# FFN gate/up stage: order of the raw weight load and the transposed store, scaling in two halves, sums on VectorE in place of GpSimd

### What does this kernel compute?

```python
def linear_dsv3(x, wq, w_scale):
    T, K = x.shape
    N = wq.shape[0]
    xq, xs = act_quant(x)
    xdq = (xq.reshape(T, K // BS, BS) * xs[:, :, None]).reshape(T, K)
    wdq = (wq.reshape(N // BS, BS, K // BS, BS) * w_scale[:, None, :, None]).reshape(N, K)
    return xdq @ wdq.T
...
g = linear_dsv3(xf, w1, w1_scale)     # xf: 1792 tokens x 1024, w1 and w3: 3584 x 1024
u = linear_dsv3(xf, w3, w3_scale)
h = jax.nn.silu(g) * u
y = linear_dsv3(h, w2, w2_scale)      # w2: 1024 x 3584
```

### What was edited?

The raw load of the next block is issued ahead of the store of `wT`; both wait for the same four transposes. ScalarE scales a raw block in two halves, after products 3 and 4, instead of at once after product 2, and VectorE transposes the quarters in the order of those halves, one after product 4, one after product 5, two after product 6. The four sums of the gated blocks (`Sh`) move from GpSimd to VectorE, after products 1 to 4 of the next block, in another order. The four sums of the second half's token blocks move from GpSimd to VectorE too, to places given by `T_AT`, and the last of them is written to `t2` in place of `b21`. GpSimd keeps only the sums for `w2`.

```diff
+                T_AT = {(NM - 4, 1): 0, (NM - 4, 2): 1, (NM - 2, 5): 2, (NM - 1, 2): 3}
...
@@ sync @@
                             if mi + 2 < NM:
+                                if mi + 3 < NM:
+                                    sp.wait_ge(wT_made, 4 * mi + 12)
+                                    load_raw(sp, mi + 3)
                                 store_wT(mi + 2)
-                                if mi + 3 < NM:
-                                    load_raw(sp, mi + 3)
...
@@ gpsimd @@
                         for mi in range(2 * NM):
-                            if mi >= 2 and mi % 2 == 0:
-                                hidden_sums(mi // 2 - 1)
-                            if mi == NM - 2:
-                                x_sums(1, False)
-                            if mi == NM - 1:
-                                x_sums(1, True)
                             if mi > NM and mi % 2 == 1:
                                 down_sums((mi - NM) // 2)
-                        hidden_sums(2 * NP - 1)
...
@@ scalar @@
-                        def scale_raw(mi):
+                        def scale_raw(mi, s):
                             p, m = mi // 2, mi % 2
                             act.wait_ge(raw_loaded, 64 * (mi + 1))
                             for a in range(2):
-                                for s in range(2):
-                                    part = raw[:, 4 * a:4 * a + 4, s * P:(s + 1) * P]
-                                    nc.scalar.activation(part, part, ACT.Copy,
-                                                         scale=sc13[:, m, 2 * p + a, s:s + 1]
-                                                         ).then_inc(raw_scaled, 1)
+                                part = raw[:, 4 * a:4 * a + 4, s * P:(s + 1) * P]
+                                nc.scalar.activation(part, part, ACT.Copy,
+                                                     scale=sc13[:, m, 2 * p + a, s:s + 1]
+                                                     ).then_inc(raw_scaled, 1)
...
-                                if i == 2 and mi + 2 < NM:
-                                    scale_raw(mi + 2)
-                                if i == 3 and mi >= NM and mi % 2 == 0:
+                                if i in (3, 4) and mi + 2 < NM:
+                                    scale_raw(mi + 2, i - 3)
+                                if i == 5 and mi >= NM and mi % 2 == 0:
                                     scale_raw2((mi - NM) // 2)
...
@@ vector @@
                         def make_wT(mi, n):
-                            r, s = n // 2, n % 2
+                            r, s = n % 2, n // 2
+                            if r == 0:
+                                dve.wait_ge(raw_scaled, 4 * mi + 2 * s + 2)
                             if n == 0:
-                                dve.wait_ge(raw_scaled, 4 * mi + 4)
...
+                        def hidden_sum(P_, k):
+                            h = hb[:, P_ % 2, :, 0:TB]
+                            left, right, op = ((h[:, H12, :], h[:, H22, :], ALU.add),
+                                               (h[:, H11, :], h[:, H12, :], ALU.subtract),
+                                               (Sh[:, 0, :], h[:, H11, :], ALU.subtract),
+                                               (h[:, H21, :], Sh[:, 1, :], ALU.subtract))[k]
+                            if k == 0:
+                                dve.wait_ge(h_done, 4 * P_ + 4)
+                                wait(dve, sh_stored, 64 * P_)
+                            if k >= 2:
+                                dve.wait_ge(Sh_made, 4 * P_ + k - (k == 2))
+                            nc.vector.tensor_tensor(Sh[:, (0, 2, 1, 3)[k], :], left, right, op
+                                                    ).then_inc(Sh_made, 1)
...
+                                if 1 <= i <= 4 and mi >= 2 and not up:
+                                    hidden_sum(mi // 2 - 1, i - 1)
+                                if (mi, i) in T_AT:
+                                    x_sums(1, T_AT[mi, i])
                                 if mi == NM - 1:
                                     split_x(1, i)
...
-                                if i >= 3 and mi + 2 < NM:
-                                    make_wT(mi + 2, i - 3)
+                                if i >= 4 and mi + 2 < NM:
+                                    for n in ((0,), (1,), (2, 3))[i - 4]:
+                                        make_wT(mi + 2, n)
```

More of the change, by code:

```diff
@@ L1167, in x_source @@
                     return (block_of(0, 0), t2(g), block_of(0, 1), t1[:, :, :],
-                            block_of(1, 0), block_of(1, 0), block_of(1, 1))[i]
+                            block_of(1, 0), t2(g), block_of(1, 1))[i]
                 def wait_wT(eng, mi):
@@ L1205, in store_h @@
                                              ).then_inc(h_stored[P_ % 2], 16)
-                            for k, i in enumerate((4, 1, 3, 6)):
-                                sp.wait_ge(Sh_made, 4 * P_ + k + 1)
+                            for n, (k, i) in enumerate(((0, 4), (2, 3), (1, 1), (3, 6))):
+                                sp.wait_ge(Sh_made, 4 * P_ + n + 1)
                                 sp.dma_start(h_scr[i, :, p, hcols(g)], Sh[:, k, :]
@@ L1214, in load_raw2 @@
                             else:
-                                sp.wait_ge(T_made, 8)
+                                sp.wait_ge(x_lo, 7 + 6)
                             cols = w2.rearrange("(c i) (p q n) -> p q i c n", i=BL, p=NP, q=Q4)
@@ L1259, in _ @@
                     def _(pool):
[L1260 to L1289, removed]
                         def down_sums(p):
@@ L1349, in split_x @@
                             if i in (1, 2, 3, 5):
-                                act.wait_ge(T_made, 4 * g + {1: 2, 2: 3, 3: 1, 5: 4}[i])
+                                act.wait_ge(T_made, 4 * g + {1: 3, 2: 2, 3: 1, 5: 4}[i])
                             if g:
@@ L1373, in _ @@
                         act.wait_ge(sc_placed, 3 * Q4)
-                        scale_raw(0)
+                        scale_raw(0, 0)
+                        scale_raw(0, 1)
                         for i in range(3):
@@ L1377, in _ @@
                             split_w(0, i)
-                        scale_raw(1)
+                        scale_raw(1, 0)
+                        scale_raw(1, 1)
                         for i in range(3, 7):
@@ L1458, in split_x, with x_sums @@
                             to_lo(XL[:, i, :, :], x_source(g, i), XH[:, i, :, :]).then_inc(x_lo, 1)
-                        def x_sums(n):
+                        def x_sums(g, n):
                             b11, b12, b21, b22 = (block_of(s, t) for s in range(2) for t in range(2))
[L1462 to L1465, removed]
+                            out, left, right = ((t1[:, :, :], b12, b11), (b12, b22, b12),
+                                                (t2(g), b22, t1[:, :, :]), (t2(g), b21, t2(g)))[n]
+                            if n in (1, 2, 3):
+                                dve.wait_ge(T_made, 4 * g + {1: 1, 2: 1, 3: 3}[n])
+                            if g:
+                                dve.wait_ge(x_loaded_, 16)
+                                if n == 2:
+                                    dve.wait_ge(wT_made, 4 * NM)
                             if n == 3:
-                                dve.wait_ge(T_made, 2)
-                                dve.wait_ge(x_lo, 5)
+                                dve.wait_ge(x_lo, 7 * g + 2)
                             nc.vector.tensor_tensor(out, left, right, ALU.subtract
@@ L1484, in _ @@
                         sums(0)
-                        x_sums(0)
+                        x_sums(0, 0)
                         split_x(0, 0)
                         split_w(0, 0)
-                        x_sums(1)
+                        x_sums(0, 1)
+                        x_sums(0, 2)
                         split_x(0, 1)
                         split_w(0, 1)
-                        x_sums(2)
                         split_x(0, 2)
                         split_w(0, 2)
+                        x_sums(0, 3)
                         for n in range(4):
@@ L1496, in _ @@
                         for i in range(3, 7):
-                            if i == 5:
-                                x_sums(3)
                             split_x(0, i)
@@ L1535, in _ @@
                                     hidden(P_, b, su[:, slot, :], i - 2)
-                                if i >= 3 and mi + 2 < NM:
-                                    make_wT(mi + 2, i - 3)
+                                if i >= 4 and mi + 2 < NM:
+                                    for n in ((0,), (1,), (2, 3))[i - 4]:
+                                        make_wT(mi + 2, n)
                                 if i < 4 and mi >= NM and up:
                                     make_w2T((mi - NM) // 2, i)
+                        for k in range(4):
```

(1 more changed line is left out.)

### What did one profiled run look like?

The page is one execution under the profiler, slowest core; times in us unless marked ns, Lnnn a source line. Parts: engine busy times, 40 slices in busy tenths (PEclk is TensorE's granted clock), DMA queues, the critical chain, the costliest instruction groups (busy, mean ns, idle before and its releaser), DMA issues. The chain is left out here.

```text
span 2663.8 us, 35356 instructions
## 1 busy us (share of the span) xinstructions
PE 2461.4 (92%) x12682; PEld 2098.8 (79%) x12682; DVE 1688.1 (63%) x2635; ACT 973.4 (37%) x1673; POOL 570.9 (21%) x309
## 2 busy tenths in 40 slices
PE   7998999999996996898898988899999968999999
PEld 6988878787872885787887877799999956888887
DVE  6425777777764444767767777888888844445442
ACT  3121544454444212443333333444443322222221
POOL 1000444545455000001101013233333310000000
PEclk9999999999997998899998988999999988999999
DMA  7535454545443544455555462666666666455552
GB/s 219 171 84 152 134 151 131 140 135 149 114 115 99 154 136 133 125 168 155 131 152 144 119 164 68 170 199 199 199 190 187 180 236 212 152 174 155 176 173 83
DMA packets 365224, 408.02 MB, mean 153 GB/s; under 512 B 125360, under 2 KB 323632, under 8 KB 356000
## 3 DMA queue, kind: packets, MB, share of 16 engines
q1 hardware_dynamic: 365088, 406.21, 53.9%
HBM read 252.99 MB, written 152.70 MB: 152 GB/s over the span
## 5 line engine op out<-in xcount | busy, mean ns | idle before, releaser
L84 PE MATMUL bank<-g_XH,g_WH 128*128 128x448 f32 x1568 | 595.1, 380 | 108.0 <-DVE g_su L1474 78.3
L85 PE MATMUL bank<-g_XL,g_WH 128*128 128x448 f32 x1568 | 591.0, 377 | 0.0
L86 PE MATMUL bank<-g_XH,g_WL 128*128 128x448 f32 x1568 | 590.1, 376 | 0.0
L84 PEld LDWEIGHTS bank<-g_XH,g_WH 128*128 128x128 f32 x1568 | 305.6, 195 | 145.5 <-DVE g_WL L90 116.5
L90 DVE TENSOR_TENSOR g_WL<-stash,g_WH 128x512 fp32r<-128x512 f32 x392 | 285.0, 727 | 175.7 <-ACT g_WH L1345 170.9
L1345 ACT ACTIVATE g_WH<-stash 128x512 fp32r<-128x512 f32 x392 | 235.8, 624 | 361.4 <-PE bank L86 142.5
L696 DVE TENSOR_REDUCE a_nm<-bank 112x1 f32<-112x375 f32 x512 | 264.9, 531 | 116.9 <-PE bank L831 113.4
L85 PEld LDWEIGHTS bank<-g_XL,g_WH 128*128 128x128 f32 x1568 | 305.9, 195 | 29.0
L86 PEld LDWEIGHTS bank<-g_XH,g_WL 128*128 128x128 f32 x1568 | 305.0, 194 | 30.1
L84 PE MATMUL bank<-d_BH,d_AH 128*128 128x512 f32 x686 | 269.1, 392 | 33.9 <-DVE d_AL L90 33.9
L800 ACT ACTIVATE a_pr<-bank 125x448 f32<-125x448 f32 x384 | 204.8, 545 | 207.0 <-PE bank L907 152.7
(11 more groups left out here) (136 smaller groups left out, 4255.8 us busy)
## 6 DMA issues: line engine op xcount, KB each, us to landing
stash<-h_scratch SPq DMA_DIRECT2D x49, 896.0 KB, 5.7
stash<-in_L_ffn_w SPq DMA_DIRECT2D x168, 256.0 KB, 6.8
weight_scratch<-stash SPq DMA_DIRECT2D x28, 1024.0 KB, 5.2
stash<-weight_scratch SPq DMA_DIRECT2D x28, 1024.0 KB, 7.2
h_scratch<-g_Sh SPq DMA_DIRECT2D x112, 224.0 KB, 3.3
down_scratch<-xT SPq DMA_DIRECT2D x98, 256.0 KB, 3.0
stash<-down_scratch SPq DMA_DIRECT2D x14, 1792.0 KB, 8.5
stash<-in_ctx SPq DMA_DIRECT2D x48, 500.0 KB
```

The source lines that it names most:

```text
L84: pe.matmul(acc, lh, rh, start=first, stop=False, skip_group_check=onto)
L85: pe.matmul(acc, lh, rl, start=False, stop=False, skip_group_check=onto)
L86: return pe.matmul(acc, ll, rh, start=False, stop=last, skip_group_check=onto)
```

### What were the times without the change?

| what | value |
|---|---|
| time, median of 3 runs (lowest to highest) | 2658.05 us (2654.51 to 2660.98) |
| the profiled execution: time, span | 2665.88 us, 2663.8 us |
| TensorE (PE) busy; granted clock over the span | 2461.4 us, 92%; 0.955 |
| VectorE (DVE), ScalarE (ACT), GpSimd (POOL) busy | 1688.1, 973.4, 570.9 us |
| first and last of the additions into `g_su` (the stage's extent) | 1086.1 and 2155.2 us |
| GpSimd's four gated sums, mean of one (28 times each) | 1.150, 1.301, 1.425, 1.540 us |
| GpSimd's four token sums for the second half (once each) | 4.408, 4.323, 4.414, 4.907 us |
| raw weight load: 168 DMAs of 256 KB, median from issue to landing | 6.8 us |
| store of `wT`: 28 DMAs of 1024 KB, median from issue to landing | 5.2 us |

### Faster or slower?

The edit saved 1.3% of the run time.

| | before | after |
|---|---|---|
| time, median of 4 runs (lowest to highest) | 2659.52 us (2654.51 to 2665.82) | 2626.57 us (2621.82 to 2630.39) |
| span of the profiled execution; granted clock | 2663.8 us; 0.955 | 2624.0 us; 0.969 |

The ratio after to before is 0.9874, 95% interval 0.9847 to 0.9901: faster by 33 us, less than half of what was forecast.

A forecast was written before the change was run, and what follows sets the result against it. TensorE should be the bound and was not quite, held back by the single raw buffer's loop. First half 56 us plus change of halves 15 us, 71 us, gave 2587 us; a higher clock made it 2582 us, range 2558 to 2618.

The forecast's parts named there:

- the first half's mechanism: First half: raw load behind the 1 MB store, ScalarE scales 10.1 us after its issue, VectorE stands still, TensorE runs dry.
- The step that failed: Second half: VectorE, 83% busy there, should still fit the gated sums, 4 times about 0.6 us in two blocks.
- The raw load's loop: First half, single raw buffer: earlier load and later scaling in halves give 17.7 us per block, 28 times 2.0 us, 56 us.
- The 5 us that the forecast took off for the clock at the end: Whole kernel: the stalls gone also leave the clock up, so 2582 us in place of 2587 us.
- the load would come 3 to 4 us earlier: First half: the raw load, issued ahead of the store, should land some 3 to 4 us earlier.
- The change of halves: Between the halves: four GpSimd sums of over 4 us become VectorE work of about 2.4 us each; 15 of 30 us return.
- about no more work: VectorE: gated sums cost 4 times about 0.6 us in two blocks, but its own sums are freed of GpSimd contention.
- The rival of the forecast: Both halves: VectorE falls behind by 1 us per block, load no earlier; 56 blocks end at about 2700 us; slower 0.04.
- The contention: VectorE: a sum of 512 columns took 1.63 us while GpSimd was adding, a split of the same width 0.69 us.

### Why was the prediction right and wrong?

The forecast was 2582 us; the kernel takes 2626.57 us, outside the range of 2558 to 2618 that was given. The direction and the first half's mechanism were right. The step that failed is the second half, which was put at no loss: it lost 62.5 us.

**Main cause.** The change makes two large moves of opposite sign. Issuing the raw load ahead of the 1 MB store of `wT` unlocks the first half: done alone on the kernel before, it took the time from 2665 to 2587 us. Moving the four gated sums from GpSimd to VectorE, after products 1 to 4, holds back the DMA queue in the second half: done alone, it took the time from 2665 to 2728 us. The queue's program stores these sums before it issues the next load of `wT`, so the load left 15.8 us after the gated blocks' store instead of 9.6, and ScalarE, VectorE and then TensorE waited for it. With the whole change kept and only that load issued ahead of the stores, the kernel took 2567 us; with the whole change kept and only the gated sums back on GpSimd, 2559 us.

**The raw load's loop: right, and mis-sized.** The forecast put 28 blocks at 2.0 us each, 56 us. The issue times of the raw loads, from the 2nd to the 27th, show 82.7 us over 25 blocks (524.2 to 441.6 us): 21.0 us per block became 17.7, 3.3 us each. The 17.7 was forecast; the term that was mis-sized is the base. It was put at 19.7 us per block, read from a single stretch of 100 us with 426 matmuls. The next stretch had 383, and four together give the rate:

```profile
1100.00:1500.00 400.00, 354.49 (x1625) 321.46 (x1624) 281.65 (x425) 150.24 (x264) 57.11 (x40) 0.93 0.56 149
```

1625 matmuls are 19.3 blocks of 84, 20.7 us each. After the change TensorE has no gap left in the same 400 us, with 1937 matmuls, 17.3 us per block:

```profile
1100.00:1500.00 400.00, 400.00 (x1937) 363.35 (x1936) 340.60 (x555) 189.02 (x322) 0.00 (x0) 1.00 0.60 177
```

The clock helped. At 4.84 matmuls per us the 312 that were missing before are 64 us. TensorE was idle for 45.5 of them; the other 19 us are, as an estimate, what the clock had cost. The granted clock of 0.93 over these 400 us is a mean of two levels: after a gap from about 1328 to 1332 us, for instance, it stood at 0.50 (1.2 GHz) from 1332 to 1338 us, and at 1.00 (2.4 GHz) from 1340 to 1346 us. The 5 us that the forecast took off for the clock at the end were in part counted already, since its 17.3 us per block was read at a granted clock of 1.00.

That the load would come 3 to 4 us earlier was a little high. With the order of the two DMAs alone changed it was 2.4 us, and the median from issue to landing of a raw load fell from 7.3 to 5.1 us. The Trainium skill, "DMA: Bandwidth & Descriptors", section "Queues, rings and completion order", says that each DMA engine takes the descriptors of a ring in order; these landing times agree, in that a load behind the store takes 2.2 us longer, and a store behind the load 2.5 us longer (median 5.2 before, 7.7 us with the order changed).

**The change of halves: right in size, its cause not shown.** 15 us were forecast from the token sums of the second half, which left GpSimd; 14.3 us came (70.0 to 55.8 us). No run moved these sums alone. With the order of load and store alone changed the stretch took 67.0 us, and with the gated sums alone moved 65.0 us, so a part of the 14.3 us may belong to these.

**The second half: the step that failed.** The forecast held that the gated sums fit, "in the second half, where it is 83% busy", and looked no further. That asks whether VectorE has the time, and it had: its work per block of 84 matmuls rose only from 14.3 to 14.8 us in the second half (281 us for 1646 matmuls, 253 us for 1437), and from 14.6 to 14.8 us in the first, "about no more work" as forecast. What had to be asked is who waits for the sums, and what stands behind that waiter. The sums went from the start of a block to after products 1 to 4, some 6 us later; nothing computes with them there, but the queue that stores them also loads the next weights. In the first half the same wait does no harm, since the load behind it waits for its buffer anyway: the stores of the sums were issued by 1290.6 us, and the raw load left at 1297.3 us. The rival of the forecast, VectorE falling behind in both halves by 1 us per block to about 2700 us (56 us more would be 2714), has the loss in the wrong place: the first half ran without a gap, and with the load moved ahead VectorE carried all its work at 475 matmuls per 100 us. With the sums on GpSimd the second half was 8 us shorter than with the load moved, so up to 8 us of the 62 could be VectorE's; but TensorE's idle time differs by only 2 us there (4.8 and 7.0 us between 1600 and 2000 us).

**The contention: seen, and worth nothing to the first half.** VectorE's sums of 512 columns did shorten in the first half, from means of 893 to 1183 ns beside GpSimd to 684 to 693 ns. The Trainium skill, "SBUF — State Buffer", section "Who interferes with whom", says that a VectorE instruction with two SBUF inputs contends with a GpSimd instruction that reads SBUF; the trace agrees. But with the gated sums moved alone, the first half took 530.1 us against 524.2 before; and with the sums back on GpSimd and the load first, TensorE still set the pace, 435.1 us. VectorE was not what the first half waited for. Between 1100 and 1500 us of the kernel before it waited 115.8 us for ScalarE's splits, and ScalarE 117.9 us for the raw load; after the change these waits were 10.6 and 5.5 us.

**What the other parts add.** With the store put back ahead of the raw load, the first half took 481.5 us against 524.2 before, so the scaling in halves and the other moves together are worth 42.7 us when the load is late, but 10.7 us (452.2 to 441.6) when it is early. These gains overlap because both shorten the same loop until TensorE is the bound. The parts of that remainder were not run one by one.

### What carries over to other kernels?

Before moving work that is off the critical path to a later place, list what waits for its result, and for a DMA queue everything that the queue's program issues after that wait: a store that nobody needs soon can hold the load that everybody needs next. Where the buffers are free, try the loads for the next block ahead of the stores in a queue; here this was worth 79 us for the raw load and 59 us for the `wT` load (2627 to 2567 us). Read a rate from several periods of the loop, not from one stretch that may cut it favourably.

### What did the runs show of the hardware that was not expected?

TensorE without a gap and at a granted clock of 1.00 shows two paces in the same code of the first half: 486 matmuls per 100 us in the profile of the changed kernel, 495 in the profile of the changed kernel with the `wT` load issued ahead of the stores, an edit that acts on the second half:

```profile
1300.00:1400.00 100.00, 100.00 (x485) 90.84 (x484) 84.26 (x138) 48.12 (x82) 0.00 (x0) 1.00 0.59 171
```

```profile
1300.00:1400.00 100.00, 100.00 (x495) 92.68 (x495) 85.89 (x142) 49.24 (x83) 0.00 (x0) 1.00 0.58 171
```

The pace can also change within one execution: with only the order of raw load and store changed in the kernel before, the line from 1300 to 1400 us counts 486 matmuls, and a line of the second half, also without a gap, 495:

```profile
1700.00:1800.00 100.00, 100.00 (x495) 92.67 (x494) 83.39 (x120) 43.10 (x83) 32.10 (x23) 1.00 0.66 195
```

The first half of the first two profiles differs by 7.7 us (441.6 and 433.9 us), as the two paces would have it. The cause stays open. Differences of that size between the stage times of two single profiles, the 8 us of the second half above among them, are not shown to come from the code.
